# Two elementwise products of a weight quantization, moved from VectorE to GpSimd

### Which function is being tuned?

```python
def ternary_quant(w_fp32, g=64):
    w = w_fp32.astype(jnp.bfloat16)
    w_g = w.reshape(-1, g)
    scale = jnp.clip(jnp.mean(jnp.abs(w_g), axis=-1, keepdims=True), 1e-08, None)
    q = jnp.clip(jnp.round(w_g / scale), -1, 1)
    w_hat = (q * scale).reshape(w.shape)
    return w + jax.lax.stop_gradient(w_hat - w)
...
# per core: x is (2048, 2048); w_gate_up (16384, 2048); w_proj (2048, 8192)
gu = einsum('bsd,hd->bsh', xn, ternary_quant(w_gate_up))
h = silu(gate) * up
out = x + attention(xn, wq, wk, wv, wo) + rms_norm(h) @ ternary_quant(w_proj).T
```

### What was edited?

The product with the sign and the product with the scale run on GpSimd. The first writes into aw_t in place of u_t, the second reads aw_t. `Pipe.add` takes a flag for computing operations on GpSimd, which count by 1 on a semaphore of their own, and the increment is kept with each operation.

```diff
-    def add(self, eng, fn, reads=(), writes=(), group=None):
-        is_dma = eng in ("sync", "gpsimd")
-        grp = group if group is not None else eng
+    def add(self, eng, fn, reads=(), writes=(), group=None, compute=False):
+        is_dma = eng in ("sync", "gpsimd") and not compute
+        grp = group if group is not None else ("gpsimdc" if (eng == "gpsimd" and compute) else eng)
...
-        self.stream[eng].append((fn, waits, grp))
+        self.stream[eng].append((fn, waits, grp, inc))
...
                 pp.add("vector", (lambda sl=sl: lambda e: e.tensor_tensor(
                     u3, a3, thb, ALU.is_gt))(),
                     reads=[f"awt{sl}", "thf"], writes=["ut"])
-                pp.add("vector", (lambda sl=sl: lambda e: e.tensor_tensor(
-                    u3, u3, s3, ALU.mult))(),
-                    reads=[f"ut", f"sgt{sl}"], writes=["ut"])
-                pp.add("vector", lambda e: e.tensor_tensor(h3, u3, scb, ALU.mult),
-                       reads=["ut", "scbf"], writes=[WH])
+                pp.add("gpsimd", (lambda sl=sl: lambda e: e.tensor_tensor(
+                    a3, u3, s3, ALU.mult))(),
+                    reads=["ut", f"sgt{sl}"], writes=[f"awt{sl}"], compute=True)
+                pp.add("gpsimd", (lambda sl=sl: lambda e: e.tensor_tensor(
+                    h3, a3, scb, ALU.mult))(),
+                    reads=[f"awt{sl}", "scbf"], writes=[WH], compute=True)
```

More of the change, by code:

```diff
@@ L107, in drain_dmas @@
         self.stream["vector"].append(
-            (lambda e: e.engine_nop(), waits, "vector"))
+            (lambda e: e.engine_nop(), waits, "vector", 1))
     def emit_block(self):
@@ L118, in inner @@
                 def inner(e):
-                    inc = 16 if name in ("sync", "gpsimd") else 1
                     watermark = {}
-                    for fn, waits, grp in streams[name]:
+                    for fn, waits, grp, inc in streams[name]:
                         for sm, pv in sorted(waits.items()):
```

### What does the profiler show before the change?

The page is one execution under the profiler, slowest core; times in us unless marked ns, Lnnn a source line. Parts: engine busy times, 40 slices in busy tenths (PEclk is TensorE's granted clock), DMA queues, the critical chain, the costliest instruction groups (busy, mean ns, idle before and its releaser), DMA issues.

```text
span 9720.0 us, 73863 instructions; the slowest of 8 cores (9698.1 to 9720.0 us)
## 1 busy us (share of the span) xinstructions
PE 4889.1 (50%) x24416; PEld 2464.7 (25%) x24416; DVE 3211.7 (33%) x4343; ACT 2463.3 (25%) x3794; POOL 165.9 (2%) x316
## 2 busy tenths in 40 slices
PE   2111111111115388875458885544788744457887
PEld 2111111001002133332223332222333322333333
DVE  2777774445443410003430001344100034441000
ACT  3544453223230311101331100144111013441110
POOL 0000000000000000000000000000000000000000
PEclk5555555555557599987559997755899965559998
DMA  6333334222220033340003343100333410003333
GB/s 126 93 95 93 94 94 99 64 65 60 62 69 28 7 110 118 121 136 26 9 27 119 117 125 98 35 1 1 96 118 118 134 39 16 1 1 100 118 119 123
DMA packets 360788, 747.42 MB, mean 77 GB/s; under 512 B 27360, under 2 KB 232416, under 8 KB 358368
## 3 DMA queue, kind: packets, MB, share of 16 engines
q1 hardware_dynamic: 319584, 587.49, 18.5%
q0 software_dynamic: 40832, 155.21, 8.5%
HBM read 730.01 MB, written 134.22 MB: 89 GB/s over the span
## 4 chain that ended last, share of the span: by engine, by line
PE 41%; DVE 13%; ACT 8%; issue 5%; DMA 2%; DVEq 0%; ACTq 0%; POOLq 0%; POOL 0%
PE p_out L909 9%; PE pB L842 9%; PE pA L830 9%; PE pA L536 3%; ACT big_sb L679 3%; DVE mst_sb L663 3%; PE pT L721 3%; PE p_out L789 2%; DVE rkb_sb L564 2%; DVE big_sb L848 2%; ACT hsq L852 2%; DMA out<-outb 1%; DVE big_sb L727 1%; ACT big_sb L646 1%; PE pC L856 1%
## 5 line engine op out<-in xcount | busy, mean ns | idle before, releaser
L300 PE MATMUL pW<-ident_sb,what 128*128 128x128 bf16 x3072 | 358.1, 309 | 2180.8 <-DVE what L267 2180.8
L909 PE MATMUL p_out<-wst,big_sb 128*128 128x512 bf16 x4096 | 919.8, 389 | 160.3 <-DVE outb L921 160.3
L842 PE MATMUL pB<-xnT_sb,wst 128*128 128x512 bf16 x4096 | 925.8, 379 | 0.0
L830 PE MATMUL pA<-xnT_sb,wst 128*128 128x512 bf16 x4096 | 925.2, 379 | 0.0
L300 PEld LDWEIGHTS pW<-ident_sb,what 128*128 128x128 bf16 x3072 | 312.5, 143 | 2226.5 <-issue 2226.5
L848 DVE TENSOR_TENSOR big_sb<-As,pB 128x512 bf16<-128x512 f32 x256 | 176.1, 688 | 2100.6 <-PE pB L842 2100.6
L261 DVE TENSOR_TENSOR u_t<-aw_t,th_f 128x2048 bf16<-128x2048 bf16 x192 | 440.1, 2292 | 717.5 <-ACT aw_t L241 717.3
L679 ACT ACTIVATE big_sb<-big_sb,mst_sb 128x512 bf16<-128x512 f32 (+3 forms) x640 | 414.2, 648 | 965.3 <-DVE mst_sb L666 965.3
L909 PEld LDWEIGHTS p_out<-wst,big_sb 128*128 128x128 bf16 x4096 | 408.1, 100 | 671.0 <-issue 210.5
L247 DVE TENSOR_REDUCE gsum<-wnat 128x32 f32<-128x2048 bf16 x192 | 437.4, 2278 | 287.5 <-DMA wnat<-wp 158.7
L842 PEld LDWEIGHTS pB<-xnT_sb,wst 128*128 128x128 bf16 x4096 | 400.7, 98 | 483.3
(11 more groups left out here) (91 smaller groups left out, 5070.9 us busy)
## 6 DMA issues: line engine op xcount, KB each, us to landing
wst<-wguT_s SPq DMA_DIRECT2D x512, 512.0 KB, 3.3
wst<-wpT_s SPq DMA_DIRECT2D x256, 512.0 KB, 3.7
wnat<-wgu POOLq DMA_DIRECT2D x128, 512.0 KB, 5.5
wguT_s<-pstage SPq DMA_DIRECT2D x128, 512.0 KB, 2.6
wnat<-wp POOLq DMA_DIRECT2D x64, 512.0 KB, 5.1
wpT_s<-dstage SPq DMA_DIRECT2D x256, 128.0 KB, 1.7
wst<-wqT_s SPq DMA_DIRECT2D x64, 512.0 KB, 3.3
wst<-woT_s SPq DMA_DIRECT2D x64, 512.0 KB, 3.8
```

The source lines that it names most:

```text
L300: ins = e.transpose(pW[pwp][:, b * 128:(b + 1) * 128], srcT[:, blk * 128:(blk + 1) * 128], ident_sb[:])
L830: ins = e.matmul(pA[:], wst_sb[wr1][:, dc * 128:(dc + 1) * 128], xnT_sb[:, dc * 512:(dc + 1) * 512], start=(dc == 0), stop=(dc == DC - 1))
L842: ins = e.matmul(pB[:], wst_sb[wr2][:, dc * 128:(dc + 1) * 128], xnT_sb[:, dc * 512:(dc + 1) * 512], start=(dc == 0), stop=(dc == DC - 1))
L909: ins = e.matmul(p_out[:, t * 512:(t + 1) * 512], big_sb[:, hc * 512 + t * 128: hc * 512 + (t + 1) * 128], wst_sb[wr][:, (hc % 4) * 512:(h ...
```

### What were the times without the change?

| what | value |
|---|---|
| time before, two runs | 9727.07 and 10177.95 us (median 9952.51) |
| the profiled execution's own time | 9721.83 us |
| its span on the slowest core | 9720.0 us |
| PE / DVE / ACT / POOL busy | 50% / 33% / 25% / 2% |
| gate/up tiles (128) | about 173 to 1603 us of the span |
| w_proj tiles (64) | about 1760 to 2860 us of the span |
| granted TensorE clock in the weight stage | 0.50 to 0.51 from 150 to 2600 us |

### What happened to the run time?

The edit cost 13.6% of the run time.

The changed kernel takes 1.1362 times the time of before, 95% interval 1.1297 to 1.1426. Before, the shortest executions took 9,718 to 9,727 us; the changed kernel's took 11,057 to 11,063 us, so the loss is about 1,335 us.

What follows compares the result with a forecast made beforehand. The prediction saw no engine full in the weight stage and a loop closing through GpSimd's loads and products as the bound. 9,720 + 1,610 (1,220 gate/up, 390 w_proj) gave 11,330 us; forecast 11,300, range 10,750 to 11,950.

Steps and rivals of the forecast that it cites:

- relieving VectorE gains nothing: Weight stage: taking 1.23 + 2.29 us per tile from VectorE gains little, the products staying in series before the transposes.
- the loads lose their lead: GpSimd's in-order queue: the next tile's load stands behind both products, closing a loop of 11.5 us plus the products.
- The price of a product on GpSimd: Each quantized tile's products: 4.6 us each as likely, an estimate; gate/up tile 20.7 us, +1,220 us over 128 tiles.
- floor of 4.6: Lowest price of both GpSimd products, each at VectorE's 2.29 us; with it the time would be 10,520 us.
- w_proj: The 64 w_proj tiles: the store wait hides one increase in four, then 5.6, 9.5 and 9.5 us; +390 us.
- The two terms: Weight stage losses that were summed: +1,220 us for the 128 gate/up tiles and +390 us for w_proj.
- The way to "not slower": Weight stage: loads still early, GpSimd multiplying at VectorE's speed, tile 11.17 us, time 9,720 us; within 2% 2%, faster 1%.

### Why was the prediction right?

**The main cause.** The weight stage is a loop of operations that wait for each other, and the change lengthens it twice: the two products take 7.65 us on GpSimd instead of 3.52 on VectorE, and since GpSimd also issues the loads, in order, the load of the next tile now waits for them. A gate/up tile went from 11.20 to 19.05 us. The mean tile in the four combinations, each a kernel that was run:

| us per gate/up tile | products on VectorE | products on GpSimd |
|---|---|---|
| loads issued ahead | 11.20 (before) | 15.59 |
| load behind the products | 15.68 | 19.05 (the change) |

In whole times: with the products left on VectorE and only the load held back until the scale product had ended, the kernel took 10,425 us. With both products on GpSimd and the loads issued two tiles ahead, it took about 10,490 us. With both it took 11,057, against 9,720 before. With only the scale product on GpSimd and the load behind it, it took 10,531 us, at 16.2 us a tile, between the corners as the loop has it.

A tile closes two loops, and takes as long as the longer. One runs through ScalarE: copies, absolute value, comparison, products, transposes, copies. In the timelines it has 11.17 us with VectorE's products and 15.56 with GpSimd's. The other runs through the load: load, reduction, threshold, comparison, products, next load. It has 15.82 us with VectorE's products (15.68 as a mean) and 18.92 with GpSimd's, and it closes only where the load is not issued ahead. The products lie in both loops, so their price is paid either way; the load's time is paid only in the second.

Alone the two costs are 705 and 770 us, together 1,337 and not 1,475. The reason can be read from the second loop. Behind VectorE's scale product it was 6.27 us from the product's end to the next reduction (0.54 of it before the load starts), behind GpSimd's own 5.09, with no gap in front of the load. So when the products moved, the second loop grew by 3.10 us, though the products grew by 4.13 and the first loop by 4.39. That the load needs no handover when GpSimd itself ran the product is seen; why it then also reached the reduction sooner after its start (5.15 us against 5.73) was not tried.

**That relieving VectorE gains nothing: right.** The forecast said that the products stay in series, wherever they run. VectorE lost 658 us of work, and its idle time before the reduction grew from 287.5 to 2,818.8 us. It was not full in the weight stage before (1,112 us of the 1,442 from 158 to 1,600 us), and the products that it gave away remained between the comparison and the transposes.

**That the loads lose their lead: right, and worth about half of the loss.** Holding the loads back cost 705 us by itself (53% of the 1,337), and issuing them ahead again won back 567 (42%). The prediction closed the new loop with the load 5.5, threshold 3.5, comparison 2.3 and handovers 0.2, 11.5 us without the products. The trace after has 5.15 + 3.53 + 2.45 = 11.13 us up to the sign product and 0.2 between the products, 11.3 in all.

**The price of a product on GpSimd: the term that was too large.** No row had it, and the forecast doubled VectorE's 2.29 us for each, 9.2 us for both, as an estimate. They took 4.04 + 3.61 = 7.65 us, between that and its floor of 4.6. That made the tile 20.7 us instead of 19.05, and gate/up +1,220 us instead of the +996 measured. The Trainium skill (GPSIMD Engine Reference, section Elementwise) gives 4,497 ns for an fp32 operation of this length; the bf16 products here took 4.04 and 3.61 us, and for them the measurement decides. VectorE stands idle while they run, so these prices hold nothing of two engines getting in each other's way.

**w_proj: the form right, the size too large for the same reason.** The w_proj tiles go in groups of four, and ScalarE waits for the stores of a group before the first copies of the next. The forecast let this wait hide one tile's increase in four, and charged 5.6 us to the next and 9.5 to two more, 390 us in all. It didn't say where the 5.6 came from; it is what both products were to add, 9.2 less 3.52, as this tile's weights land during the wait. The steps measured are +4.4, +7.7 and +7.8 us, times 16 groups 318 us; the class grew by 311. The 4.4 us is the ScalarE loop's growth and the other two are the load loop's, so the group shows both loops in one kernel.

**The predicted time.** 11,330 by the sum and 11,300 as the forecast, against 11,057 us: a loss of 1,610 was summed and 1,337 measured. The range was 10,750 to 11,950, and the measured time is inside it. The two terms were 224 and 79 us too large. The measured growth of the two classes is 1,307 us, so about 30 us of the 1,337 are not in them; no run shows where they lie.

**The way to "not slower": neither condition held, and either alone would not have been enough.** It needed loads that still go out early and GpSimd products at VectorE's speed. With loads issued ahead but the real GpSimd products the time was still about 10,490 us, and with VectorE's products but late loads 10,425.

**TensorE's clock plays no part in the weight stage's loss.** Its granted clock there was 0.50, the 1.2 GHz level, on core 1 before and on core 4 after. On core 7 of the same execution after it was 0.99 from 150 to 2,700 us, the 2.4 GHz level, and yet its gate/up tiles took 2,428 us beside core 4's 2,419. Before, core 0 had 0.87 from 150 to 2,100 us, and its gate/up tiles took 1,422.6 us, core 1's 1,422.7.

### What carries over to other kernels?

Before work is moved to a less busy engine, look at what else stands in that engine's queue. If it issues loads, a long operation between them takes away their lead; here that cost 705 us with nothing else changed, and in the changed kernel, with its slower products, issuing the loads two tiles ahead won back 567. Then ask what the stage waited for. In the kernel before, VectorE's comparison stood idle for 1.82 us in each tile until ScalarE's absolute value was done; moving work that stays in series behind it could not shorten that wait. And write down every loop that a tile closes, with its length: the longest is the time, an operation in all of them is paid in full, and one that lies in a shorter loop alone costs nothing.

### What did the runs show that was not expected?

The two products have the same shape and type and cost differently, and in opposite order on the two engines: with the sign 1.23 us on VectorE and 4.04 on GpSimd, with the scale of a group (an operand that is repeated over 64 columns) 2.29 and 3.61. So the ratio is 3.3 for one and 1.6 for the other, where the forecast had one factor. With the same buffers as in the changed kernel the sign product on VectorE again took 1.23 us, so the buffer it writes is not the reason. Why GpSimd is faster with the repeated operand was not tried.

A load issued by GpSimd right behind its own product started with no gap (1508.80 + 3.61 = 1512.41, and the load at 1512.35); behind VectorE's product it started 0.54 us after its end. That the late load with VectorE's products (15.68 us a tile) and the early load with GpSimd's (15.59) come out nearly equal is chance: they are the lengths of two different loops.
